# Every other split cast moved to ScalarE, and GpSimd's clears put behind the norm, in a decoder layer

## The chip, the cores and the metric

One core of one Trainium2 chip runs the whole kernel. The metric is the device time of one execution in microseconds (us), as the median of several runs. In the profile's rows PE is TensorE's matmuls and PEld its weight loads, DVE is VectorE, ACT is ScalarE, POOL is GpSimd and SP is SyncE, which issues most DMAs.

## The reference

A decoder layer on x of 2048 rows by 256 columns, in three sublayers, each added to x after a layer norm of x:

```
x = x + causal_self_attention(norm(x))            # one head of 256
x = x + cross_attention(norm(x), ctx, mask)       # 16 heads of 16, 1601 context rows, biases
x = x + ffn_block(norm(x))                        # 16-head causal attention behind a second
                                                  # norm, then a mixture of 16 experts, top 2
```

The two 16-head stages compute q = (x Wq + bq) / 4, k = x Wk + bk, scores q k', a softmax, and its product with v.

## The kernel before

The work is staged: cross-attention keys, self-attention, cross-attention queries and heads, causal heads, experts. Each engine has its own program, in order, and semaphores join them.

**The split.** The 16-head scores are computed with bf16 matmuls, but the keys and queries have to be held to nearly f32. So each key or query tile of 128 rows by 512 columns is split into three bf16 parts: first = bf16(full), second = bf16(full - first), third = bf16((full - first) - second). There are 32 items: 0 to 7 are the cross keys (`ck`, the last two only 65 columns wide), 8 to 15 the cross queries (`cq`), 16 to 31 the causal stage's keys and queries (`f`, with `fk` and `fq`). An item passes through five engines:

- TensorE (`pe_split`, L216): two f32 matmuls into one of four PSUM banks.
- ScalarE (`act_split`, L230): evacuates the bank twice, as f32 to `s_full` and as bf16 to part 0, each with a bias. It first waits until the DMA of item n-4 has landed (`part_out`), since there are `SB` = 4 buffers.
- VectorE (`dve_split`): L241 subtracts part 0 from `s_full` into `s_rest`; L244 casts `s_rest` to bf16, part 1. At the cross keys two statistics of the first norm (L267) follow each item.
- GpSimd (`pool_split`, L250): `s_rest` minus part 1, part 2.
- SyncE (`sp_split`, L257): one DMA takes the three parts to DRAM.

From DRAM they come back in another layout: `load_keys` (L997) and `load_q` (L1004) issue seven DMAs each into `k_mem` and `qm_mem`. Beside the seven rows of parts stand three rows (partitions 96 to 98) for a shift: keys hold -1 there, queries hold zeros at first. `heads_clear` (L835) writes the -1 for one head, a DMA copies it to the others (`keys_minus_one`, L942), and `queries_clear` (L842) zeroes the three query buffers. TensorE's first score matmul (L592) waits for these and for the DMAs.

**The order around the causal stage.** VectorE: norm 3 (`dve_norm`: aggregates at L274, then 16 normalisations of 128x256, L281, from `h_sb` to `xn`), then the turn (`dve_turn`, L317: 16 evacuations of TensorE's transposes, PSUM to `xnT`, with the norm's weight and bias), then `dve_split` for `f`, then `dve_values` (L348: the values, PSUM plus a bias). TensorE: `pe_turn` (transposes, L304), `pe_split`, `pe_values` (L333), heads. GpSimd: `pool_rstd` (L290, L292), `heads_clear`, `queries_clear`, `pool_split`, `pool_bias` (L361, an addition over 128x4096). SyncE: `sp_split`, then `causal_sync` with the loads. GpSimd's program there reads:

```python
            pool_rstd(pool, 3, 2)
            pool.wait_ge(norms[3].rstd, 1)
            heads_clear(pool, C)
            pool.wait_ge(C.minus_one, 1)
            queries_clear(pool, C)
            pool.wait_ge(C.shift_clear, 3)
            pool_split(pool, split_range["f"])
```

At the cross queries the order is similar, but there GpSimd's clears come behind its split.

Of the kernel before, what the change touches and what calls it, by code (L numbers as in the profile page):

```python
# [23 lines left out]
ACT = mybir.ActivationFunctionType  # L24
# [4 lines left out]
NT = S // P  # L29
# [25 lines left out]
SB = 4  # L55
# [12 lines left out]
def decoder_program(nc, a):  # L68
    ctx = ExitStack()
    with ctx:  # L70
# [6 lines left out]
        def sem(name):  # L77
            return ctx.enter_context(nc.semaphore(name))
# [36 lines left out]
        s_rest = x_mem[:, 1, :].rearrange("p (r t) -> p r t", r=SB)  # L115
        s_parts = probsT_mem[:, 4096:4096 + SB * 3 * BANK // 2].bitcast(BF16)\
# [28 lines left out]
        vecT_done, vec_ready, ctxT_done, ctxT_ready = map(  # L145
            sem, ["vecT_done", "vec_ready", "ctxT_done", "ctxT_ready"])
        wT_done, wT_ready = sem("wT_done"), sem("wT_ready")
        part_mm, part_full, part_op, part_last = map(sem, ["part_mm", "part_full", "part_op", "part_last"])
        part_out = [sem(f"part_out{n}") for n in range(SB)]
        val_mm, val_ready = sem("val_mm"), sem("val_ready")  # L150

# [10 lines left out]
        norms = [Norm(n) for n in range(5)]  # L162
# [30 lines left out]
        split_items = []  # L193
# [11 lines left out]
        def vec(name, half):  # L205
            i = 2 * VECS.index(name) + half
            return vecs[:, i:i + 1]
# [11 lines left out]

        def act_split(act, items):

            for n in items:
                kind, h, c, w = split_items[n]
                act.wait_ge(part_mm, n + 1)
                if n >= SB:
                    act.wait_ge(part_out[n % SB], 16 * (n // SB))
                for out in (s_full[:, n % SB, 0:w], s_parts[:, n % SB, 0, 0:w]):
                    ins = act.activation(out, pS[:, n % 4, 0:w], ACT.Identity, bias=vec(split_vec[kind], h),  # L230
                                         scale=-0.25 if kind[1] == "q" else 1.0)
                ins.then_inc(part_full, 1)

        def dve_split(dve, items):
            for n in items:
                kind, h, c, w = split_items[n]
                rest = s_rest[:, n % SB, 0:w]
                dve.wait_ge(part_full, n + 1)
                if n >= SB:
                    dve.wait_ge(part_last, n - SB + 1)  # L240
                dve.tensor_tensor(rest, s_full[:, n % SB, 0:w], s_parts[:, n % SB, 0, 0:w], ALU.subtract)\  # L241
                   .then_inc(part_op, 1)
                dve.wait_ge(part_op, 2 * n + 1)
                dve.tensor_copy(s_parts[:, n % SB, 1, 0:w], rest).then_inc(part_op, 1)  # L244

        def pool_split(pool, items):
            for n in items:
                kind, h, c, w = split_items[n]
                pool.wait_ge(part_op, 2 * n + 2)
                pool.tensor_tensor(s_parts[:, n % SB, 2, 0:w], s_rest[:, n % SB, 0:w], s_parts[:, n % SB, 1, 0:w],  # L250
                                   ALU.subtract).then_inc(part_last, 1)

# [31 lines left out]
        def pool_rstd(pool, n, last):  # L284

            ln = norms[n]
            pool.wait_ge(ln.aggr, NT)
            if last is not None:
                pool.wait_ge(norms[last].xn, NT)
            pool.tensor_scalar(rstd[:, :], meanvar[:, :, 1], EPS, None, ALU.add).then_inc(ln.eps, 1)  # L290
            pool.wait_ge(ln.eps, 1)
            pool.tensor_tensor(rstd[:, :], rstd[:, :], half_neg[:, :], ALU.pow).then_inc(ln.rstd, 1)  # L292
# [64 lines left out]
        def pool_bias(pool, n, resid, norm):  # L357

            pool.wait_ge(bo_in, 16 * (n + 1))
            pool.wait_ge(norm.xn, NT)  # L360
            pool.tensor_tensor(resid, resid, bias_o[n].unsqueeze(1).to_broadcast([P, NT, D]), ALU.add)\  # L361
                .then_inc(bias_added, 1)
# [470 lines left out]
        def heads_clear(pool, st):  # L833

            pool.memset(st.keys[SHIFT_AT:SHIFT_AT + SHIFTS, 0, :], -1.0).then_inc(st.minus_one, 1)  # L835

        def queries_clear(pool, st):

            for n in range(3):
                if n:  # L840
                    pool.wait_ge(st.shift_clear, n)
                pool.memset(st.q[SHIFT_AT:SHIFT_AT + SHIFTS, n, :, :], 0.0).then_inc(st.shift_clear, 1)  # L842

        def pool_scale(pool):

            for t in range(NT):
                pool.wait_ge(scale_in[t % 2], 16 * (t // 2 + 1))
                if t:
                    pool.wait_ge(scale_done, t)
                pool.tensor_scalar(mask_rows[t % 2], mask_rows[t % 2], NEG_SCALE, None, ALU.mult)\  # L850
                    .then_inc(scale_done, 1)
            pool.wait_ge(scale_done, NT)
# [355 lines left out]
        def pool_tables(pool):  # L1208
            pool.wait_ge(val_ready, KC + 2 * NT)
            pool.memset(before, 1.0).then_inc(tri_ready, 1)  # L1210
            pool.memset(ones_sq, 1.0).then_inc(tri_ready, 1)
            pool.wait_ge(tri_ready, 1)
            pool.affine_select(out=before, in_=before, compare_op=ALU.is_gt, fill=0.0, base=0, pattern=[[1, P]],
                               channel_multiplier=-1).then_inc(tri_ready, 1)
# [261 lines left out]
        @block.gpsimd  # L1476
        def _(pool):
            pool.memset(ident[:, :], 0.0).then_inc(ident_ready, 1)
            pool.memset(half_neg[:, :], -0.5).then_inc(half_ready, 1)
            pool.memset(causal[:, :], 0.0).then_inc(causal_ready, 1)  # L1480
            pool.wait_ge(ident_ready, 1)
            pool.affine_select(out=ident[:, :], in_=ident[:, :], compare_op=ALU.not_equal, fill=1.0, base=0,
                               pattern=[[-1, P]], channel_multiplier=1).then_inc(ident_ready, 1)
            pool.memset(v_aug[:, :, :, :], 1.0).then_inc(vones_ready, 1)
            pool.wait_ge(causal_ready, 1)

            pool.affine_select(out=causal[:, S - P:S + P], in_=causal[:, S - P:S + P], compare_op=ALU.is_ge,
                               fill=CAUSAL, base=0, pattern=[[-1, 2 * P]], channel_multiplier=1).then_inc(causal_ready, 1)
            pool_split(pool, split_range["ck"])
            pool.memset(v_a[:, :, D:D + 1], 1.0).then_inc(vones_ready, 1)  # L1490
            pool.wait_ge(half_ready, 1)
            pool_rstd(pool, 0, None)
            pool.wait_ge(norms[0].rstd, 1)
            pool.wait_ge(wT_done, 3)
            heads_clear(pool, B)
            pool.wait_ge(B.minus_one, 1)
            pool_scale(pool)
            pool_rstd(pool, 1, 0)
            pool_split(pool, split_range["cq"])
            pool.wait_ge(part_last, N_CK + N_CQ)  # L1500
            queries_clear(pool, B)
            heads_pool(pool, B)
            pool.wait_ge(norms[2].rstd, NQB)
            pool_rstd(pool, 3, 2)
            pool.wait_ge(norms[3].rstd, 1)
            heads_clear(pool, C)
            pool.wait_ge(C.minus_one, 1)
            queries_clear(pool, C)
            pool.wait_ge(C.shift_clear, 3)
            pool_split(pool, split_range["f"])  # L1510
            pool_bias(pool, 1, h_sb, norms[3])
            pool_tables(pool)
            pool.wait_ge(tri_ready, 3)
            heads_pool(pool, C)
            moe_pool(pool)
# [74 lines left out]
        @block.scalar  # L1590
        def _(act):
            act.wait_ge(vec_ready, 2)
            act_split(act, split_range["ck"])
            for j in range(8):
                h, c = j % 2, j // 2
                act.wait_ge(qa_mm, 2 * j + 1)
                act.activation(qT[:, h, c * BANK:(c + 1) * BANK], pS[:, (2 * j) % 4, :], ACT.Copy,
                               scale=-1.0 / 16.0).then_inc(qa_q, 1)
            act_values(act, val_range["a"])
            attention_a_act(act)  # L1600
            act_split(act, split_range["cq"])
            heads_act(act, B)
            act_split(act, split_range["f"])
            heads_act(act, C)
            moe_act(act)
# [5 lines left out]
        def _(dve):  # L1611
# [18 lines left out]
            for n in split_range["ck"]:  # L1630
                dve_split(dve, [n])
                for t in (2 * n, 2 * n + 1):
                    dve_stats(dve, 0, t, x_sb)
# [17 lines left out]
            dve_norm(dve, 1, x_sb, xn)  # L1651
            dve_turn(dve, 1)
            dve_split(dve, split_range["cq"])

            dve.memset(pV[:, :], 0.0).then_inc(pv_clear, 1)
# [32 lines left out]
```

## Time and profile before

| | |
|---|---|
| time, median of 3 runs | 2167.06 us (2166.48 to 2168.41) |
| the profiled execution | 2167.46 us |
| its span | 2165.8 us |
| cross keys split, TensorE's first matmul to GpSimd's last third part | 15.9 to 36.0 us |
| cross queries split | 277.5 to 299.0 us |
| causal norm (L281) | 1205.8 to 1217.2 us |
| causal split | 1224.5 to 1261.9 us |
| first causal score matmul (L592) | 1280.7 us |

The span is what the profile covers; the execution's own time has a little more around it. Times of rows count from the span's start.

### The profile page before, as it was taken

The numbers are of one execution on the slowest core, as the hardware profiler recorded it, in microseconds if no ns is written. First come the engines' busy times: TensorE is split into PE (matmuls) and PEld (weight loads), VectorE is DVE, ScalarE is ACT, GpSimd is POOL, SyncE is SP. The second block draws the span as 40 slices with busy tenths as digits, with TensorE's granted clock in tenths as the row PEclk, the third lists the DMA queues.
The fourth block names the chain that finished last, engine by engine and source line by source line (L and its number), as shares of the span: only waits on it lengthen the run. The fifth ranks groups of instructions, "written<-read, shape, count | busy, mean of one in ns | idle before, by whom it ended". The sixth has DMA issues, their size and how long they took to land. (4 is left out here: it accounts for less than half of the span.)

```text
span 2165.8 us, 29066 instructions
## 1 busy us (share of the span) xinstructions
PE 1758.4 (81%) x9640; PEld 834.5 (39%) x9640; DVE 1452.4 (67%) x3924; ACT 1135.1 (52%) x1434; POOL 823.9 (38%) x542
## 2 busy tenths in 40 slices
PE   5889878878878878888787578999999984399990
PEld 4556522222322232223222244433333333288880
DVE  5232389999899999999993768888888815011112
ACT  1221115878777877887888225666656670022220
POOL 3056143666566656665666441101010002400005
PEclk9999967999999999999998779999999995699995
DMA  5966144353322432242210142110100011155534
GB/s 158 107 223 243 49 128 119 84 169 106 87 78 70 114 86 70 72 115 75 78 31 1 51 139 60 42 37 19 33 20 10 1 46 56 43 204 200 183 135 117
DMA packets 138248, 197.99 MB, mean 91 GB/s; under 512 B 15266, under 2 KB 108842, under 8 KB 138111
## 3 DMA queue, kind: packets, MB, share of 16 engines
q1 hardware_dynamic: 133758, 185.21, 29.4%
q0 software_dynamic: 4352, 11.09, 1.7%
q8 instruction: 70, 1.15, 0.2%
q14 instruction: 68, 0.55, 0.1%
HBM read 157.73 MB, written 39.69 MB: 91 GB/s over the span
## 5 line engine op out<-in xcount | busy, mean ns | idle before, releaser
L592 PE MATMUL pT<-k_mem,qm_mem 115*128 115x400 bf16 (+5 forms) x1112 | 379.5, 356 | 94.8 <-DVE xnT L750 69.7
L617 PE MATMUL pS<-qm_mem,k_mem 115*128 115x512 bf16 (+2 forms) x1472 | 427.1, 370 | 3.2 <-ACT probsT_mem L695 1.1
L705 ACT ACTIVATE probsT_mem<-probsT_mem 128x1024 f32<-128x1024 f32 (+1 forms) x416 | 415.5, 1052 | 0.0
L750 DVE CUSTOM_DVE_ANT_0 pT<-pT,k_mem 128x400 f32<-128x400 f32 (+1 forms) x688 | 395.8, 606 | 21.7 <-PE pT L592 21.5
L632 PE MATMUL pV<-probsT_mem,v_aug 128*17 128x512 f32 (+4 forms) x2944 | 370.6, 575 | 13.6 <-ACT probsT_mem L705 12.2
L888 POOL TENSOR_TENSOR probsT_mem<-probsT_mem,x_mem 128x1024 f32<-128x1024 f32 x128 | 303.1, 2368 | 163.2 <-ACT probsT_mem L693 158.2
L695 ACT ACTIVATE probsT_mem<-pS 128x1024 f32<-128x1024 f32 (+3 forms) x320 | 273.2, 896 | 151.0 <-PE pS L617 80.5
L693 ACT ACTIVATE probsT_mem<-pS 128x1024 f32<-128x1024 f32 (+1 forms) x208 | 213.0, 1024 | 158.0 <-PE pS L617 157.7
L592 PEld LDWEIGHTS pT<-k_mem,qm_mem 115*128 115x128 bf16 x1112 | 101.8, 98 | 413.8 <-DVE xnT L750 230.3
L888 POOL TENSOR_TENSOR probsT_mem<-probsT_mem,xnT 128x1024 f32<-128x1024 f32 (+1 forms) x80 | 189.2, 2365 | 111.5 <-ACT probsT_mem L693 107.0
L592 PE MATMUL pM<-k_mem,qm_mem 115*128 115x400 bf16 (+4 forms) x552 | 197.2, 357 | 42.4 <-DVE xnT L750 33.8
L750 DVE CUSTOM_DVE_ANT_0 pM<-pM,k_mem 128x400 f32<-128x400 f32 (+1 forms) x336 | 203.6, 606 | 9.9 <-PE pM L592 9.9
L617 PEld LDWEIGHTS pS<-qm_mem,k_mem 115*128 115x128 bf16 (+1 forms) x1472 | 141.3, 100 | 110.5 <-ACT probsT_mem L695 20.6
L753 DVE TENSOR_REDUCE x_mem<-pT 128x1 f32<-128x512 f32 x253 | 166.5, 684 | 23.1 <-PE pT L592 22.4
L767 DVE TENSOR_TENSOR probsT_mem<-pS,x_mem 128x1024 f32<-128x1024 f32 x128 | 156.5, 1223 | 12.1 <-PE pS L617 12.1
L750 DVE DVE_READ_ACCUMULATOR2_ANT xnT<- 128x1 f32 x1024 | 148.1, 145 | 0.0
L592 PEld LDWEIGHTS pM<-k_mem,qm_mem 115*128 115x128 bf16 x552 | 54.0, 98 | 210.9 <-DVE xnT L750 111.0
L902 POOL CAST x_mem<-x_mem 128x16 bf16<-128x16 f32 x16 | 3.5, 220 | 319.1 <-PE pT L592 132.9
L1275 PE MATMUL pS<-probsT_mem,k_mem 128*128 128x256 f32 x512 | 115.1, 384 | 1.2 <-DVE probsT_mem L1318 1.2
L1318 DVE TENSOR_SCALAR probsT_mem<-pT,vecs 128x256 f32<-128x256 f32 x32 | 15.9, 540 | 141.1 <-PE pT L1295 141.1
L767 DVE TENSOR_TENSOR probsT_mem<-pS,xnT 128x1024 f32<-128x1024 f32 (+1 forms) x80 | 98.0, 1224 | 12.4 <-PE pS L617 12.4
L850 POOL TENSOR_SCALAR k_mem<-k_mem 128x1601 f32<-128x1601 f32 x16 | 68.2, 4260 | 96.7 <-DMA k_mem<-in_mask_1x1xSxS_fk 96.5
(222 smaller groups left out, 2374.0 us busy)
## 6 DMA issues: line engine op xcount, KB each, us to landing
k_mem<-in_L_ffn_fc_w SPq DMA_DIRECT2D x32, 1024.0 KB, 8.2
k_mem<-mask SPq DMA_DIRECT2D x64, 400.5 KB, 3.2
k_mem<-mask SPq DMA_DIRECT2D x64, 400.0 KB, 3.2
k_mem<-in_mask_1x1xSxS_fk SPq DMA_DIRECT2D x16, 800.5 KB, 4.5
mask<-k_mem SPq DMA_DIRECT2D x16, 800.5 KB, 4.3
xnT<-mask SPq DMA_DIRECT2D x48, 256.0 KB, 3.5
qm_mem<-cq_parts SPq DMA_DIRECT2D x112, 64.0 KB, 2.9
k_mem<-fk_parts SPq DMA_DIRECT2D x112, 64.0 KB, 2.3
```

What stands on the lines that cost most here:

```text
L592: pe.matmul(y_bank(k)[:, 0:w], st.q[0:CROWS, n % 3, r, tq * P:(tq + 1) * P], st.keys[0:CROWS, GH * g + r, start:start + w], start=True, st ...
L617: mm = pe.matmul(pS[0:rows, r, 0:QB - off], st.keys[0:CROWS, GH * g + r, kt * P:kt * P + rows], st.q[0:CROWS, n % 3, r, off:QB], start=Tru ...
L632: mm = pe.matmul(pV[r * OW:r * OW + VW, off:QB], v_aug[0:rows, kt, GH * g + r, :], st.probs_of[0:rows, what % 4, r, off:QB], start=kt == 0 ...
L693: act.activation(out, pS[0:rows, 2 * what:2 * what + 2, :], ACT.Copy).then_inc(st.copied, 1)
L695: act.activation(out, pS[0:rows, 2 * what:2 * what + 2, 0:QB - off], ACT.Exp, scale=-1.0)\
L705: act.activation(out, out, ACT.Exp, scale=-1.0).then_inc(st.probs, 1)
L750: dve.tensor_tensor_reduce(scores, scores, mask, 1.0, FAR, ALU.add, ALU.min, out)\
L753: dve.tensor_reduce(out, scores, AX.X, ALU.min).then_inc(st.y_free[k % 3], 1)
L767: dve.tensor_tensor(st.probs_of[0:rows, slot % 4, 2:4, :], pS[0:rows, 2:4, :], mask_turned(kt)[0:rows, :].unsqueeze(1).to_broadcast([rows, ...
L850: pool.tensor_scalar(mask_rows[t % 2], mask_rows[t % 2], NEG_SCALE, None, ALU.mult)\
L888: pool.tensor_tensor(sums, sums, mask_turned(kt)[0:rows, :].unsqueeze(1).to_broadcast([rows, 2, QB]), ALU.add).then_inc(st.pool_added, 1)
L1275: mm = pe.matmul(pS[:, q, f % 2 * CAP:(f % 2 + 1) * CAP], w1_sb[:, j, b, f * P:(f + 1) * P], slot_xT[:, j, b, :], start=b == 0, stop=b == 1)
```

## The change

Two things. In the splits, VectorE keeps the second part's cast for even items; for odd items ScalarE does it (`act_second`), after it has evacuated the next item (the last item's cast follows at the end of the stage). The semaphore `part_op`, which counted VectorE's two operations an item, becomes `part_rest` for the subtraction and `part_second` for the cast, one for each engine. And GpSimd waits for all 16 normalisations of norm 3 before it does its clears for the causal stage.

```diff
-        part_mm, part_full, part_op, part_last = map(sem, ["part_mm", "part_full", "part_op", "part_last"])
+        part_mm, part_full, part_rest, part_last = map(sem, ["part_mm", "part_full", "part_rest", "part_last"])
+        part_second = [sem("part_second_d"), sem("part_second_a")]
...
+        def act_second(act, n):
+            w = split_items[n][3]
+            act.wait_ge(part_rest, n + 1)
+            act.activation(s_parts[:, n % SB, 1, 0:w], s_rest[:, n % SB, 0:w], ACT.Copy).then_inc(part_second[1], 1)
+
         def act_split(act, items):
...
                 ins.then_inc(part_full, 1)
+                if n % 2 == 0 and n > items[0]:
+                    act_second(act, n - 1)
+            act_second(act, items[-1])
 
         def dve_split(dve, items):
...
                 dve.tensor_tensor(rest, s_full[:, n % SB, 0:w], s_parts[:, n % SB, 0, 0:w], ALU.subtract)\
-                   .then_inc(part_op, 1)
-                dve.wait_ge(part_op, 2 * n + 1)
-                dve.tensor_copy(s_parts[:, n % SB, 1, 0:w], rest).then_inc(part_op, 1)
+                   .then_inc(part_rest, 1)
+                if n % 2 == 0:
+                    dve.wait_ge(part_rest, n + 1)
+                    dve.tensor_copy(s_parts[:, n % SB, 1, 0:w], rest).then_inc(part_second[0], 1)
 
         def pool_split(pool, items):
             for n in items:
                 kind, h, c, w = split_items[n]
-                pool.wait_ge(part_op, 2 * n + 2)
+                pool.wait_ge(part_second[n % 2], n // 2 + 1)
...
             pool.wait_ge(norms[3].rstd, 1)
+            pool.wait_ge(norms[3].xn, NT)
             heads_clear(pool, C)
```

## Rows read from the trace of the kernel before

**Rows 1.** The page, busy time of each engine.

```profile
PE 1758.4 (81%) x9640; PEld 834.5 (39%) x9640; DVE 1452.4 (67%) x3924; ACT 1135.1 (52%) x1434; POOL 823.9 (38%) x542
```

**Rows 2.** Timeline, causal norm to split: start us, us, engine, line, operation.

```profile
1205.72 1.80 POOL L835 MEMSET k_mem<- 3x2048 bf16 x1
1205.77 11.45 DVE L281 TENSOR_SCALAR x_mem<-h_mem,xnT,rstd 128x256 f32<-128x256 f32 x16 [3.52 <-POOL rstd L292]
1207.58 5.62 POOL L842 MEMSET qm_mem<- 3x2048 bf16 x3
...
1217.13 7.32 DVE L317 TENSOR_SCALAR xnT<-pS,vecs 128x256 f32<-128x256 f32 x16
...
1224.51 30.62 PE L216 MATMUL pS<-xnT,w_sb 128*128 128x512 f32 x64 [2.44 <-DVE xnT L317]
```

**Rows 3.** Timeline of VectorE, 1205 to 1212 us.

```profile
1205.77 7.58 DVE L281 TENSOR_SCALAR x_mem<-h_mem,xnT,rstd 128x256 f32<-128x256 f32 x4 [3.52 <-POOL rstd L292]
```

**Rows 4.** Timeline of VectorE, the norm before the cross queries.

```profile
267.43 5.26 DVE L281 TENSOR_SCALAR x_mem<-x_sb,xnT,rstd 128x256 f32<-128x256 f32 x16 [3.91 <-POOL rstd L292]
272.60 4.88 DVE L313 COPY xnT<-pS 128x512 f32<-128x512 f32 x8
```

**Rows 5.** All instructions of L348 (ns min/median/max, starts); GpSimd beside its last ones.

```profile
L348 DVE TENSOR_TENSOR v_aug<-pT,bias_v x29: 408/425/426, 37.3 to 1275.1; 128x256 f32<-128x256 f32 x28, 65x256 f32<-65x256 f32 x1
...
1267.82 8.84 POOL L361 TENSOR_TENSOR h_mem<-h_mem,w_sb 128x4096 f32<-128x4096 f32 x1 [5.96 <-DMA w_sb<-in_L_ffn_o_b]
```

**Rows 6.** Timeline of the causal split: its first item, then ScalarE's pace, then steady.

```profile
1230.35 0.43 DVE L244 CAST probsT_mem<-x_mem 128x512 bf16<-128x512 f32 x1
1230.92 1.16 POOL L250 TENSOR_TENSOR probsT_mem<-x_mem,probsT_mem 128x512 bf16<-128x512 f32 x1 [17.72 <-DVE probsT_mem L244]
...
1234.57 0.69 ACT L230 ACTIVATE x_mem<-pS,vecs 128x512 f32<-128x512 f32 x1 [0.45 <-PE pS L216]
...
1236.28 0.69 ACT L230 ACTIVATE x_mem<-pS,vecs 128x512 f32<-128x512 f32 x1 [0.45 <-PE pS L216]
...
1245.53 1.54 POOL L250 TENSOR_TENSOR probsT_mem<-x_mem,probsT_mem 128x512 bf16<-128x512 f32 x1 [0.36 <-DVE probsT_mem L244]
...
1247.27 0.68 DVE L241 TENSOR_TENSOR x_mem<-x_mem,probsT_mem 128x512 f32<-128x512 f32 x1
1247.43 1.54 POOL L250 TENSOR_TENSOR probsT_mem<-x_mem,probsT_mem 128x512 bf16<-128x512 f32 x1 [0.36 <-DVE probsT_mem L244]
...
1247.99 1.27 DVE L244 CAST probsT_mem<-x_mem 128x512 bf16<-128x512 f32 x1
...
1249.68 0.69 ACT L230 ACTIVATE x_mem<-pS,vecs 128x512 f32<-128x512 f32 x1 [0.62 <-DMA fk_parts<-probsT_mem]
```

**Rows 7.** Timeline, the split's last third part, and TensorE's first score matmul.

```profile
1260.71 1.15 POOL L250 TENSOR_TENSOR probsT_mem<-x_mem,probsT_mem 128x512 bf16<-128x512 f32 x1 [0.36 <-DVE probsT_mem L244]
...
1280.69 0.37 PE L592 MATMUL pT<-k_mem,qm_mem 115*128 115x128 bf16 x2 [5.63 <-DMA qm_mem<-fq_parts]
```

**Rows 8.** Timeline of TensorE, the first score matmul behind the cross queries.

```profile
301.01 0.82 PE L592 MATMUL pT<-k_mem,qm_mem 115*128 115x400 bf16 x2 [7.55 <-POOL qm_mem L842]
```

**Rows 9.** Timelines of VectorE, GpSimd and TensorE at the cross keys.

```profile
28.44 0.74 DVE L267 BATCH_NORM_STATS2 xnT<-x_sb 128x6 f32<-128x256 f32 x2
29.10 1.20 DVE L241 TENSOR_TENSOR x_mem<-x_mem,probsT_mem 128x512 f32<-128x512 f32 x1
...
28.60 1.16 POOL L250 TENSOR_TENSOR probsT_mem<-x_mem,probsT_mem 128x512 bf16<-128x512 f32 x1 [1.09 <-DVE probsT_mem L244]
...
37.80 12.08 PE L333 MATMUL pT<-w_sb,xnT 128*128 128x256 f32 x44 [8.72 <-DVE v_aug L348]
```

**Rows 10.** ScalarE's groups by line and shape: count | busy us, mean ns | idle before.

```profile
L1597 ACT ACTIVATE qm_mem<-pS 128x512 f32<-128x512 f32 x8 | 4.8, 597 | 52.0 <-PE pS L1558 52.0
...
L230 ACT ACT_TABLE_LOAD x1 | 1.3, 1283 | 18.0 <-PE pS L216 18.0
```

**Rows 11.** Busy time of each engine in a stretch: us, engines, PEclk, DMA share, GB/s.

```profile
1230.00:1232.00 2.00, 2.00 (x5) 0.88 (x5) 0.74 (x2) 0.87 (x2) 1.08 (x1) 0.91 0.00 0
```

## The prediction

> **What bounds the kernel now.** I read the page first: no engine is busy all the time (TensorE 81%, VectorE 67%, ScalarE 52%, GpSimd 38%) [rows 1], so a share of busy time says nothing about a change that touches some 70 of 2166 us. I then went by stage, with the timeline by engine around the three places where keys and queries are split (16 to 36 us for the cross keys, 281 to 299 us for the cross queries, 1228 to 1262 us for the causal stage), and asked in each what ends last.
>
> At the causal stage the norm comes first. VectorE's 16 normalisations (L281) take 11.45 us, from 1205.77 [rows 2]. The same 16 on the same shapes took 5.26 us before the cross queries, where GpSimd was idle [rows 4]. The difference has a place: GpSimd's four clears start 0.05 us ahead of the norm, at 1205.72, take 1.80 us (L835) and 5.62 us for three (L842) [rows 2], and in that time only four normalisations get through, in 7.58 us [rows 3]. One per clear: the two engines shut each other out and take turns. VectorE is in order, so the turn (L317) waits for the whole norm and starts at 1217.13; it runs 7.32 us without a gap, and TensorE's first split matmul waits for its last piece, at 1224.51 [rows 2].
>
> In the split the same exclusion sets the pace. VectorE's cast takes 0.43 us alone and GpSimd's subtraction 1.16 us; in the steady part they show 1.27 and 1.54 [rows 6]. The cast that starts at 1247.99 ends at 1249.26, 0.29 us after the GpSimd subtraction from 1247.43 to 1248.97; that one in turn began while VectorE's subtraction (1247.27 to 1247.95) was running. So the three run one behind the other, and GpSimd starts an item every 1.90 us (1245.53, 1247.43) [rows 6]. TensorE could give one every 1.72 us, as ScalarE's starts at 1234.57 and 1236.28 show, each waiting for TensorE [rows 6]. A second limit lies at the same 1.90: there are four buffers, and ScalarE starts item n+4 when the DMA of item n has landed, 2.61 us after GpSimd's end (1247.07 to 1249.68, wait ended by the DMA) [rows 6].
>
> What follows inherits the time. After the causal split the DMAs that gather keys and queries stand behind the last split, and the first score matmul waits for the last of them, 5.63 us idle [rows 7]. After the cross queries TensorE waits for GpSimd's first query clear [rows 8], which is queued behind the last split. After the cross keys TensorE sits 8.72 us until VectorE comes out of its split loop [rows 9]. Nothing here is tied to a fixed hour, so a microsecond won in any of the three reaches the end.
>
> **The change part by part.** *The clears' wait.* GpSimd now waits for all 16 normalisations before its four clears. The norm should then go as at 267.43: its turn begins 5.17 us after it (267.43 to 272.60 [rows 4]) in place of 11.36 (1205.77 to 1217.13 [rows 2]). That is -6.2 us on the path. Behind the waiting GpSimd stand the clears and the causal split's third parts. The clears need 1.80 + 5.62 = 7.4 us [rows 2] from 1211.0, so they end at 1218.5; the turn ends at 1210.9 + 7.3 = 1218.3, and GpSimd's first split item comes 6.4 us after the turn's end as now (1224.5 to 1230.92 [rows 2, 6]), at 1224.7. So GpSimd is in time by 6 us, and so is the copy of the -1 rows, which SyncE issues behind the split.
>
> The cover is the turn, and the question is whether the clears now hold up the turn. Bounds: nothing, or the four stalls again, +6.2. The nearest row is the value stage: VectorE's L348 reads PSUM and writes SBUF, as the turn does, and all its 29 runs lie between 408 and 426 ns, although a good half of the last ones run beside GpSimd's 8.84 us bias addition [rows 5]. The norm, the stalled one, reads and writes SBUF. I take nothing.
>
> *Half the casts on ScalarE.* For each odd item VectorE's cast goes, and ScalarE casts instead, after it has evacuated the next (even) item. ScalarE's cast of 512 columns doesn't stand in the trace; the nearest rows are its plain copy of 512 columns, 597 ns [rows 10], and its evacuation with a bias, 0.69 us [rows 6]. I take 0.60 us, with 0.59 and 0.69 as bounds. Copy and Identity need no table change: in the first split's stage one load of 1283 ns stands under L230 and none under the Copy of L1597 [rows 10].
>
> The pace is then a ring over four buffers. Follow an odd item n. ScalarE starts n+1 when its own buffer has landed, which is one GpSimd step after n's: VectorE's cast of the even item still ends 0.29 after GpSimd's subtraction of the odd one, GpSimd starts 0.07 later and runs 1.54 beside VectorE's next subtraction, so 1.90. ScalarE's two evacuations of n+1 occupy it for 1.18 (a step of 1.72 less its 0.45 idle is 1.27, and one operation overlaps the next by about 0.1 [rows 6]), the cast takes 0.60, GpSimd starts 0.09 later and runs 1.16, and the DMA lands 2.61 later: 1.90 + 1.18 + 0.60 + 0.09 + 1.16 + 2.61 = 7.54 us for four items. Now it is 4 x 1.90 = 7.60. What VectorE gives up, the longer way by ScalarE takes back. Bounds: with GpSimd's step uncontended (0.36 + 1.16 = 1.52 in place of 1.90) the ring takes 7.16, with GpSimd at 1.54 on the odd item too and the cast at 0.69 it takes 8.01; so -0.44 to +0.41 a turn. The causal split has about three such turns behind its start, the cross queries one. I take -0.2 us (-1.3 to +1.2) and -0.2 us (-0.5 to +0.4).
>
> The cross keys are another loop, as VectorE also does two statistics per item there. Now: GpSimd's 1.16 from 28.60 ends at 29.76, VectorE's subtraction, held off until then, ends 0.54 behind it, at 30.30 (it shows 1.20) [rows 9], the cast takes 0.43 [rows 6], and two hand-overs make 0.1: 2.23 an item, 4.46 a pair. After: behind the even item's GpSimd the odd subtraction 0.54, two statistics 0.66 (28.44 to 29.10) [rows 9] while ScalarE casts in 0.60, the next subtraction 0.54, GpSimd 1.07 (1.16 less the 0.09 of its start), the even cast's rest 0.29, 0.09, GpSimd 1.16: 4.35, so -0.11 a pair; three pairs and the two short items give -0.5 us. Bounds: without the wait for the even subtraction -0.54 a pair more, -2.0 in all; with ScalarE's cast behind the statistics in place of beside them +0.6 a pair, +1.5.
>
> The Trainium skill bears on this: by "SBUF — State Buffer", section "Who interferes with whom", the port pair that VectorE and GpSimd share is an exclusive lock, held for the whole instruction, and ScalarE waits for nobody's port. By that, the trace's 1.27 for a cast of 0.43 [rows 6] is a lock waited for, and the casts given to ScalarE leave it altogether. Were the lock the only limit, the time would be that of the first rival below, 2156.8.
>
> *Sum.* -6.2 - 0.2 - 0.2 - 0.5 = -7.1 us. The profiled execution took 2167.46 us (its span 2165.8 and 1.66 around it), so 2160.4; it lies 0.4 above the median of 2167.06, so I predict 2160.0. TensorE's clock is a term I leave at zero: its granted clock was at its lower level, 1.2 GHz, when the causal split began, and came up only from 1230 to 1232, at 0.91 in the mean [rows 11]. The 16 items take TensorE 30.62 us [rows 2] where 16 x 1.72 would be 27.5, so the start at the lower level costs 3.1, some 1.6 for each of two items; should it rise one item sooner or later, that is 1.6 either way.
>
> **Rivals.** *The splits go at TensorE's pace.* If ScalarE's cast doesn't lengthen the ring, the 1.90 falls to 1.72: 0.18 on some twelve items at the causal stage (-2.2), five at the cross queries (-0.9), and about -1.0 at the cross keys. With the norm -10.3: 2156.8. For it: the operations that shut each other out now sum, for a pair of items, to two subtractions, one cast and two GpSimd subtractions, 2 x 0.54 + 0.29 + 2 x 1.07 = 3.5 us, 1.76 an item. Against it: the ring counted above, in which the odd item waits for the next one's evacuation.
>
> *The stalls only move.* The clears hold up four pieces of the turn as they held up four normalisations. The -6.2 is gone, and -0.9 is left: 2166.2. For it: both read a scalar per partition from SBUF, which L348 doesn't. Against it: L348's even times.
>
> *ScalarE holds the ring up (slower).* Its queue is in order: the cast waits for VectorE's subtraction, and the next evacuation, with TensorE's bank behind it, waits for the cast. If the odd subtraction has to stand behind a whole GpSimd operation (+1.16) and GpSimd behind the next subtraction (+0.38), the ring takes 7.54 + 1.54 = 9.08, +1.48 for four items; over 32 items, eight turns, +11.8, against -6.2: +5.6, 2172.7. It makes the kernel slower by more than 0.2% from 1.3 us a turn. For it: subtractions of 1.20 [rows 9]. Against it: in the steady part at 1247 they take 0.68 [rows 6], and the subtraction is ready 0.5 us before ScalarE is.
>
> *Table loads.* If Copy and Identity changed tables, 16 casts would cost two loads each, 32 x 1.28 = +41 us, 2201; the rows speak against it [rows 10].
>
> **How the numbers follow.** Forecast 0.60 (its own range 2157.5 to 2162.5), TensorE's pace 0.15, stalls moved 0.14, ScalarE holding up 0.09, tables 0.02. 0.2% is 4.3 us, about what can be told from no change here, so faster means under 2162.7: the first two but for a tail of the forecast, 0.72. Within 0.2% lie the moved stalls and the mild end of ScalarE's holding up, 0.19; slower 0.09. For 8 in 10 the range takes in the first rival with a clock that rises sooner (2156.8 - 1.6, some 2155.4) and the moved stalls (2166.2), leaving out the slow ones.
>
> **What would show it.** In the profile after: L281 from the causal norm at 5.3 us for 16; the four clears beside L317, and L317 still at 7.3; the causal split's first matmul 12.5 us behind the norm's start, not 18.7; no L244 of 1.27 on odd items, a ScalarE cast near 0.6; GpSimd's steps uneven, but the last one about 30 us behind the first, as now (1230.92 to 1260.71 [rows 6, 7]). The forecast is wrong if L317 shows instructions far above 0.53 or if the time from TensorE's first split matmul to GpSimd's last split moves by more than 2 us.

## The result and the profile after

| | before | after |
|---|---|---|
| median of four executions each | 2166.77 us (2165.96 to 2168.41) | 2156.00 us (2151.68 to 2157.78) |
| the profiled execution, its span | 2167.46 us, 2165.8 us | 2157.78 us, 2156.2 us |

The ratio is 0.9946, with a 95% interval of 0.9929 to 0.9964. The kernel is faster, as forecast, but by more: 10.8 us between the medians, where 7.1 were summed up from the trace. By that ratio the 2167.06 us shown before become 2155.4 us, the low end of the range given for 8 in 10; this and the 2156.00 both lie under the forecast's own range of 2157.5 to 2162.5. A repeat in another set of runs (below) gave 2157.36 us, ratio 0.9956 (0.9942 to 0.9970).

The page's first row is the one that answers to [rows 1]. VectorE's busy time fell by 14.8 us and ScalarE's rose by 7.1; TensorE, which does the same work, is 3.3 us shorter. That last number is the first sign of the clock.

```profile
PE 1755.1 (81%) x9640; PEld 834.0 (39%) x9640; DVE 1437.6 (67%) x3908; ACT 1142.2 (53%) x1450; POOL 821.0 (38%) x542
```

**The norm.** Timeline of GpSimd, VectorE and TensorE at the causal stage (start us, us, engine, line, operation, and in brackets the idle time before it and what ended it). It answers to [rows 2].

```profile
1204.24 5.26 DVE L291 TENSOR_SCALAR x_mem<-h_mem,xnT,rstd 128x256 f32<-128x256 f32 x16 [3.52 <-POOL rstd L302]
1209.41 7.32 DVE L327 TENSOR_SCALAR xnT<-pS,vecs 128x256 f32<-128x256 f32 x16
1209.62 1.80 POOL L845 MEMSET k_mem<- 3x2048 bf16 x1 [5.49 <-DVE x_mem L291]
1211.48 5.51 POOL L852 MEMSET qm_mem<- 3x2048 bf16 x3
1216.79 29.43 PE L217 MATMUL pS<-xnT,w_sb 128*128 128x512 f32 x64 [2.73 <-DVE xnT L327]
```

The norm takes 5.26 us in place of 11.45. The clears now lie beside the turn (L327), which still takes 7.32 us. Beside the norm the four clears took 1.80 + 5.62 = 7.42 us [rows 2] and beside the turn they take 7.31, so it was VectorE that was held off there, and hardly GpSimd. The first split matmul comes 12.55 us behind the norm's start (1216.79 - 1204.24) in place of 18.74.

**The steady split.** Timelines of ScalarE, VectorE and GpSimd there, for [rows 6], with GpSimd's last third parts and the first score matmul, for [rows 7].

```profile
1234.85 3.10 POOL L260 TENSOR_TENSOR probsT_mem<-x_mem,probsT_mem 128x512 bf16<-128x512 f32 x2 [0.36 <-DVE probsT_mem L254]
...
1239.01 0.69 ACT L236 ACTIVATE x_mem<-pS,vecs 128x512 f32<-128x512 f32 x1 [0.58 <-DMA fk_parts<-probsT_mem]
1240.16 0.63 ACT L226 ACTIVATE probsT_mem<-x_mem 128x512 bf16<-128x512 f32 x1
1240.87 1.15 POOL L260 TENSOR_TENSOR probsT_mem<-x_mem,probsT_mem 128x512 bf16<-128x512 f32 x1 [1.41 <-ACT probsT_mem L226]
1241.03 1.27 DVE L254 CAST probsT_mem<-x_mem 128x512 bf16<-128x512 f32 x1
1242.38 3.10 POOL L260 TENSOR_TENSOR probsT_mem<-x_mem,probsT_mem 128x512 bf16<-128x512 f32 x2 [0.36 <-DVE probsT_mem L254]
...
1249.91 2.65 POOL L260 TENSOR_TENSOR probsT_mem<-x_mem,probsT_mem 128x512 bf16<-128x512 f32 x2 [0.36 <-DVE probsT_mem L254]
...
1271.52 0.37 PE L602 MATMUL pT<-k_mem,qm_mem 115*128 115x128 bf16 x2 [6.65 <-DMA qm_mem<-fq_parts]
```

The pattern repeats every four items: from 1234.85 to 1242.38 and on to 1249.91, 7.53 us each, where it was 7.60. In every turn of it GpSimd waits once for ScalarE's cast (1.41 us at 1240.87), and ScalarE, ahead of that cast, has waited for a DMA to free its buffer (0.58 us at 1239.01). The first score matmul again waits for the loads.

**The other two splits.** Timelines of TensorE behind the cross queries (for [rows 8]) and of VectorE, ScalarE and TensorE at the cross keys (for [rows 9]).

```profile
277.85 15.94 PE L217 MATMUL pS<-xnT,w_sb 128*128 128x512 f32 x32 [0.96 <-DVE xnT L323]
300.80 0.82 PE L602 MATMUL pT<-k_mem,qm_mem 115*128 115x400 bf16 x2 [7.01 <-POOL qm_mem L852]
```

```profile
28.67 0.74 DVE L277 BATCH_NORM_STATS2 xnT<-x_sb 128x6 f32<-128x256 f32 x2
28.78 0.63 ACT L226 ACTIVATE probsT_mem<-x_mem 128x512 bf16<-128x512 f32 x1 [0.60 <-DVE x_mem L250]
29.33 0.67 DVE L250 TENSOR_TENSOR x_mem<-x_mem,probsT_mem 128x512 f32<-128x512 f32 x1
38.26 12.02 PE L343 MATMUL pT<-w_sb,xnT 128*128 128x256 f32 x44 [8.34 <-DVE v_aug L358]
```

From the first split matmul to the first score matmul the cross queries take 22.95 us (300.80 - 277.85) in place of 23.48. At the cross keys ScalarE casts beside VectorE's statistics, as worked out, and TensorE's wait falls from 8.72 to 8.34 us.

**What the sum had not.** Two stretches of TensorE went faster, although nothing was changed in them. First the timeline of the cross heads' last projection, before and after:

```profile
1186.85 6.63 PE L667 MATMUL pT<-w_sb,h_mem 128*128 128x256 f32 x16 [0.73 <-issue]
```

```profile
1186.83 5.12 PE L677 MATMUL pT<-w_sb,h_mem 128*128 128x256 f32 x16 [0.73 <-issue]
```

Then busy time by stretch, before and after, at this projection and at the causal split's start; the number behind the five engines' busy times is the granted clock, as a share of 2.4 GHz.

```profile
1188.00:1190.00 2.00, 2.00 (x7) 1.55 (x6) 0.00 (x0) 0.00 (x0) 0.00 (x0) 0.50 0.00 0
1190.00:1192.00 2.00, 2.00 (x6) 1.64 (x5) 0.69 (x1) 0.00 (x0) 0.00 (x0) 0.50 0.00 0
1192.00:1194.00 2.00, 1.49 (x5) 0.88 (x4) 0.48 (x1) 0.00 (x0) 0.00 (x0) 0.80 0.00 0
...
1226.00:1228.00 2.00, 2.00 (x3) 0.66 (x2) 0.00 (x0) 0.00 (x0) 0.00 (x0) 0.50 0.00 0
1228.00:1230.00 2.00, 2.00 (x4) 0.88 (x3) 0.38 (x1) 1.27 (x2) 0.00 (x0) 0.50 0.00 0
```

```profile
1188.00:1190.00 2.00, 2.00 (x7) 1.62 (x6) 0.00 (x0) 0.00 (x0) 0.00 (x0) 0.57 0.00 0
1190.00:1192.00 2.00, 1.95 (x10) 1.37 (x8) 0.70 (x2) 0.00 (x0) 0.00 (x0) 1.00 0.00 0
...
1216.00:1218.00 2.00, 1.21 (x2) 0.63 (x3) 0.73 (x2) 0.00 (x0) 0.99 (x1) 0.76 0.00 0
1218.00:1220.00 2.00, 2.00 (x3) 0.68 (x2) 0.00 (x0) 0.00 (x0) 0.00 (x0) 0.50 0.03 8
1220.00:1222.00 2.00, 2.00 (x5) 0.91 (x4) 0.31 (x1) 1.26 (x2) 0.00 (x0) 0.89 0.00 0
```

The projection starts at the same hour, within 0.02 us, and takes 1.51 us less, because the clock comes to its upper level around 1190 and not past 1192. The causal split's matmuls take 29.43 us in place of 30.62: the clock dips to 0.50 behind the turn and is up again between 1220 and 1222, some 4 us into the split, where before it was up some 6 us into it, between 1230 and 1232 [rows 11].

Stage by stage, in us between the starts of the rows named (each the first of its line in its stage); every column is one profiled execution:

| from, to | before | after | forecast |
|---|---|---|---|
| span's start to first split matmul | 15.89 | 16.73 | 0 |
| first split matmul, cross keys, to norm aggregates | 20.25 | 19.85 | -0.5 |
| on to the cross-query split's first matmul | 241.39 | 241.27 | 0 |
| to first score matmul | 23.48 | 22.95 | -0.2 |
| to the last projection | 885.84 | 886.03 | 0 |
| to the causal norm | 18.92 | 17.41 | 0 |
| to the causal split's first matmul | 18.74 | 12.55 | -6.2 |
| to first causal score matmul | 56.18 | 54.73 | -0.2 |
| to the span's end | 885.11 | 884.68 | 0 |

The column differences add up to -9.6 us, which is the span's 2165.8 to 2156.2.

### The profile page after: what moved, and what is told of

Read it like the earlier page. It is cut to its first block and busy times, and to the rows that moved or that the text cites. A ratio compares the mean times of both kernels' runs of the same rounds, so it can differ in the third digit from the quotient of the medians.

```text
span 2156.2 us, 29067 instructions
## 1 busy us (share of the span) xinstructions
PE 1755.1 (81%) x9640; PEld 834.0 (39%) x9640; DVE 1437.6 (67%) x3908; ACT 1142.2 (53%) x1450; POOL 821.0 (38%) x542
## 5 line engine op out<-in xcount | busy, mean ns | idle before, releaser
L760 DVE DVE_READ_ACCUMULATOR2_ANT xnT<- 128x1 f32 x1024 | 143.6, 140 | 0.0
L777 DVE TENSOR_TENSOR probsT_mem<-pS,xnT 128x1024 f32<-128x1024 f32 (+1 forms) x80 | 97.7, 1222 | 12.7 <-PE pS L627 12.7
L1320 ACT ACTIVATE probsT_mem<-pS,qm_mem 128x256 f32<-128x256 f32 x128 | 52.8, 471 | 99.2 <-PE pS L1285 99.1
```

The source lines that it names most:

```text
L760: dve.tensor_tensor_reduce(scores, scores, mask, 1.0, FAR, ALU.add, ALU.min, out)\
L777: dve.tensor_tensor(st.probs_of[0:rows, slot % 4, 2:4, :], pS[0:rows, 2:4, :], mask_turned(kt)[0:rows, :].unsqueeze(1).to_broadcast([rows, ...
```

## The experiments

Theory A: the norm's stall is one large term, the loop over four part buffers takes back what the casts save, and the rest of the gain comes where TensorE's clock rises. The rivals have it that the casts, or nothing but the first term, made the difference; in the later runs each expectation says for itself what theory B is. The runs were made on three chips, and those on one chip share their executions of the kernel before: 2166.53 us for the first four below; 2166.93 for five buffers without the casts, the whole change with transposes at the causal split, and five buffers with transposes at three places; 2166.12 for the clears' wait with transposes, and four buffers with transposes at three places.

**The clears' wait alone** (the kernel before, with one line):

```diff
             pool.wait_ge(norms[3].rstd, 1)
+            pool.wait_ge(norms[3].xn, NT)
             heads_clear(pool, C)
```

> Clears' wait alone, casts as before. Theory A (the norm's stalls are the change's one large term, the rest of the measured gain is where TensorE's clock rises): norm 5.3 us for 16 in place of 11.45, the turn at 7.3, time about -6.2 us, 2160 to 2161, with up to 3 us more or less by the clock, which shows as a different start of the causal split or of the last projection. Theory B (the casts give more than was counted): -6.2 here too, but some 4 us behind the whole change.

Measured: 2159.28 us, ratio 0.9965 (0.9952 to 0.9979), 1.9 us behind the whole change run beside it, where theory B wanted some 4. Timelines of VectorE and TensorE:

```profile
1205.52 5.26 DVE L281 TENSOR_SCALAR x_mem<-h_mem,xnT,rstd 128x256 f32<-128x256 f32 x16 [3.52 <-POOL rstd L292]
...
1218.06 30.32 PE L216 MATMUL pS<-xnT,w_sb 128*128 128x512 f32 x64 [2.44 <-DVE xnT L317]
```

Norm to split is 12.54 us, as in the whole change; the causal split's matmuls (30.32 us) and the projection (6.65 us) stay about as they were before.

**The casts alone** (the change without that line):

```diff
-            pool.wait_ge(norms[3].xn, NT)
```

> Casts on ScalarE alone, clears beside the norm as before. Theory A (a ring over four buffers takes back what VectorE gives up): -1.2 us against before, as the three split stages of the changed kernel's profile show together (-0.4, -0.5, -0.3), so 2165 to 2166; the causal split's steady part at 7.53 us for four items against 7.60. Theory B (the casts carry the rest of the measured gain): -4 us or more, 2163 or less.

Measured: 2163.88 us, ratio 0.9988 (0.9979 to 0.9997). That is -2.65 us, between the -1.2 of theory A and the -4 of theory B, so the time decides for neither and the stages have to.

```profile
1220.26 30.27 PE L217 MATMUL pS<-xnT,w_sb 128*128 128x512 f32 x64 [2.44 <-DVE xnT L327]
```

Norm to split is 18.74 us, as before. The cross keys give 0.41 us (20.25 to 19.84), and from the causal split's first matmul to GpSimd's last third part it is 36.66 us, with 37.35 before and 37.06 with the clears' wait alone, whose matmuls (30.32 us) took as long as here (30.27). So the casts are worth about 0.4 us there, and 0.2 up to the first score matmul (55.95 us with the clears' wait alone, 55.72 here). Steady, four items take 7.53 us, as theory A had it. The largest gain of this trace, 2.47 us at the cross queries, comes with split matmuls of 14.00 us in place of 15.93, and so with the clock, which differs there between executions (see the last section). The two parts' medians add up: -7.25 and -2.65 us make -9.9, against -9.2 for the whole change beside them.

**The whole change again:**

> The changed kernel once more, beside the others on one chip. Theory A: its level is the sum of the two parts, -6.2 and -1.2, with a spread of some us from run to run by TensorE's clock: 2157 to 2160. Theory B: 2156 again, some 4 us ahead of the clears' wait alone. In its profile the stretches that differ from the first profile of this kernel are those in which the granted clock differs.

Measured: 2157.36 us (2155.56 to 2158.49), ratio 0.9956. Its trace shows what the first one showed: the projection 5.12 us, the causal split's matmuls 29.43 us, 12.55 us from norm to split. So the sooner rise at these two places stands in both traces of this kernel and is not the chance of one execution.

**Five part buffers** (the whole change, with a fifth buffer for the parts; `s_full` and `s_rest` keep four):

```diff
+PB = 5
...
-            .rearrange("p (r c t) -> p r c t", r=SB, c=3)
+            .rearrange("p (r c t) -> p r c t", r=PB, c=3)
...
+                if n >= PB:
+                    act.wait_ge(part_out[n % PB], 16 * (n // PB))
                 if n >= SB:
-                    act.wait_ge(part_out[n % SB], 16 * (n // SB))
+                    act.wait_ge(part_rest, n - SB + 1)
```

> The whole change with five buffers in place of four for the three parts (the f32 buffers and banks stay at four), so that ScalarE waits for the DMA of five items before. Theory A (the ring over four buffers sets the pace): the causal split goes at TensorE's 1.72 us an item, its last third part some 33.3 us behind the first matmul in place of 35.8 (-2.4), the cross queries -1, the cross keys unchanged: 3 us ahead of the whole change. Theory B (VectorE and GpSimd shutting each other out set it): no more than 1 us ahead.

Measured: 2154.46 us, ratio 0.9944 (0.9930 to 0.9958), 2.9 us under the whole change. Timelines of GpSimd in the steady part and of ScalarE:

```profile
1237.28 1.27 POOL L263 TENSOR_TENSOR probsT_mem<-x_mem,probsT_mem 128x512 bf16<-128x512 f32 x1 [0.29 <-ACT probsT_mem L227]
1238.91 1.53 POOL L263 TENSOR_TENSOR probsT_mem<-x_mem,probsT_mem 128x512 bf16<-128x512 f32 x1 [0.36 <-DVE probsT_mem L257]
1240.71 1.30 POOL L263 TENSOR_TENSOR probsT_mem<-x_mem,probsT_mem 128x512 bf16<-128x512 f32 x1 [0.27 <-ACT probsT_mem L227]
...
1228.55 0.69 ACT L239 ACTIVATE x_mem<-pS,vecs 128x512 f32<-128x512 f32 x1 [0.45 <-PE pS L218]
1231.98 0.69 ACT L239 ACTIVATE x_mem<-pS,vecs 128x512 f32<-128x512 f32 x1 [0.45 <-PE pS L218]
```

A pair of items takes 3.43 us (1237.28 to 1240.71), 1.72 an item: TensorE's pace, the first rival's, and ScalarE now waits for TensorE once in each pair. The pause of 1.4 us for ScalarE is gone. From the split's first matmul to its last third part it is 33.96 us, where theory A had 33.3. So it was the four buffers that kept the casts from paying.

**Five part buffers without the casts** (the clears' wait, all casts on VectorE, and the same fifth buffer):

> The clears' wait and five part buffers, with all casts still on VectorE. Theory A (before the change VectorE and GpSimd, which run one behind the other, set the 1.90 us an item; the four buffers only happen to give the same): GpSimd still starts an item every 1.90 us, and the time is that of the clears' wait alone, 2159.3, within 1 us. Theory B (the ring over four buffers set the 1.90 us): GpSimd starts an item every 1.72 us, and the time falls by 2 to 3 us, to about 2156.5; then the fifth buffer alone does what the casts need it for, and moving the casts is worth nothing in the steady part.

Measured: 2160.86 us, ratio 0.9973 (0.9963 to 0.9983), 1.6 us above the 2159.3 expected but on another chip; the interval overlaps that of the clears' wait alone. GpSimd's timeline:

```profile
1245.45 1.54 POOL L253 TENSOR_TENSOR probsT_mem<-x_mem,probsT_mem 128x512 bf16<-128x512 f32 x1 [0.36 <-DVE probsT_mem L247]
1247.35 1.54 POOL L253 TENSOR_TENSOR probsT_mem<-x_mem,probsT_mem 128x512 bf16<-128x512 f32 x1 [0.37 <-DVE probsT_mem L247]
```

Still 1.90 us an item, as theory A had it. Before the change there were two limits of the same length, VectorE and GpSimd in turn and the buffers. Taking away the first leaves 7.53 / 4 = 1.88, taking away the second 1.90, taking away both 1.72.

**TensorE kept busy ahead of the causal split** (the whole change, with transposes whose results nobody reads):

```diff
+        def pe_warm(pe, bank, count):
+            for k in range(count):
+                pe.transpose(bank, ident[:, :], ident[:, :])
...
+            pe_warm(pe, pV[:, 0:P], 64)
             pe_turn(pe, 2, 3, xn)
+            pe_warm(pe, pV[:, 0:P], 12)
```

> The changed kernel, with TensorE given 64 idle transposes ahead of the causal turn's own and 12 behind them; their results are overwritten and nothing waits for them but TensorE itself. Theory A (a part of the gain is only where TensorE's granted clock rises): TensorE is busy through the norm, so the clock is at its upper level when the causal split's first matmul starts. The 64 split matmuls, 29.43 us in the changed kernel and 30.62 before, take 27.5 to 28 us, and from the first split matmul to the first score matmul it is about 53 us in place of 54.7: some 1.5 to 2 us faster than the changed kernel run beside it in the other comparison (2157.4), so about 2155.5. Theory B (the clock at a stage's start costs nothing, since the ring over the four part buffers catches up): the split matmuls are shorter, but the first score matmul comes as late as before, and the time stays at 2157.4.

Measured: 2159.11 us, ratio 0.9964 (0.9950 to 0.9977). The five executions lie far apart, at 2151.72 (the profiled one) and 2157.79 to 2159.72. Timelines of TensorE, with the cross-query split's matmuls, and of ScalarE:

```profile
277.01 14.00 PE L217 MATMUL pS<-xnT,w_sb 128*128 128x512 f32 x32 [0.79 <-DVE xnT L327]
...
1210.64 27.73 PE L217 MATMUL pS<-xnT,w_sb 128*128 128x512 f32 x64 [1.29 <-DVE xnT L331]
...
1238.69 0.69 ACT L236 ACTIVATE x_mem<-pS,vecs 128x512 f32<-128x512 f32 x1 [2.62 <-DMA fq_parts<-probsT_mem]
```

The clock is up from the first matmul, and 27.73 us is what the theory gave. But it wasn't held up through the norm: the 64 transposes ahead of the turn were over at 1192.78 us, the turn's own began 6.10 us later, and from 1198 to 1206 the granted clock was 0.50. It rose during the turn's second half, between 1206 and 1208; this run doesn't tell what either group of idle transposes did by itself. The first score matmul comes only 0.41 us sooner behind it (54.32 against 54.73 us), because ScalarE once waits 2.62 us and GpSimd with it 2.56, some 1.2 more than in the other turns of the loop. A load of instructions (0.02 MB, between 1235 and 1237 us) stands just there; whether it is the cause is taken up with the next run. As a time this run decides nothing.

**The same with all casts on VectorE** (the clears' wait alone, and these transposes):

> The clears' wait alone, all casts on VectorE, with the idle transposes at the causal turn (64 ahead of it, 12 behind). It measures the disputed term by itself, without the casts. Theory A: the split matmuls take about 27.7 us in place of 30.3; GpSimd's first item comes some 1.7 us sooner, and the first three steps between its items, 2.43, 2.24 and 2.03 us with the clock at its lower level, fall to 1.90; so from the first split matmul to the first score matmul it is about 53.3 us in place of 55.95, and the time is about 2156.7 against 2159.3. Theory B: the later items wait for VectorE and GpSimd anyway, so that stage keeps its 55.9 and the time its 2159.3.

Measured: 2158.51 us (2156.20 to 2162.72), ratio 0.9968 (0.9956 to 0.9980), no less than without them. In its trace the matmuls take 27.73 us and the stage 54.32 in place of 55.95, -1.6 of the 2.6 expected. Here too one turn of the loop is late, behind a load of instructions between 1240 and 1243 us; in the whole change's trace that load falls between 1215 and 1225 us, ahead of the steady part. In these two traces it comes some 25 us behind the split's first matmul, in the other nine at most 8.1 us behind it, and none of the nine has such a late turn. That speaks for it as the cause, but no run moves the load alone. TensorE's matmuls and ScalarE's wait in the late turn:

```profile
1217.43 27.73 PE L216 MATMUL pS<-xnT,w_sb 128*128 128x512 f32 x64 [0.66 <-DVE xnT L321]
...
1245.41 0.69 ACT L230 ACTIVATE x_mem<-pS,vecs 128x512 f32<-128x512 f32 x1 [2.27 <-DMA fq_parts<-probsT_mem]
```

So the traced stages shrink in both kernels when the clock is up, and the medians of both don't show it. Where the untraced executions lose it again is open.

**TensorE kept busy at three places**, with four buffers and with five: also ahead of the turn for the cross queries and inside the last turn, ahead of the experts' router.

```diff
+                if n == 3 and p == 4:
+                    pe_warm(pe, pV[:, 0:P], 30)
...
             pe_turn(pe, 3, N_EXPERTS, h_sb)
+            pe_warm(pe, pV[:, 0:P], 12)
...
+            pe_warm(pe, pT[:, 0, 0:P], 36)
             pe_turn(pe, 1, 1, xn)
+            pe_warm(pe, pT[:, 0, 0:P], 4)
```

> The changed kernel (four part buffers) with the idle transposes for TensorE at the same three places as in the kernel with five buffers: ahead of the turn for the cross queries, at the causal turn, and ahead of the expert stage. Theory A (TensorE's clock at a stage's start is a term of its own): from the first split matmul to the first score matmul 21.0 us in place of 22.95 at the cross queries and 53.0 to 54.3 in place of 54.7 at the causal stage, and 92.8 in place of 96.1 from the causal heads' last projection to the experts' first matmul; together about 2150 to 2152. Theory B (the gains of the kernel with five buffers and idle transposes need the fifth buffer; with four, ScalarE's wait for its buffer takes them back): only the router's 3.3 us stay, about 2154.

Measured with four buffers: 2149.55 us (2144.22 to 2153.23), ratio 0.9926 (0.9914 to 0.9938). Cross queries 21.01 us, causal split to scores 53.07, last projection to experts 92.79, all as theory A had them. The causal split's matmuls are 1.70 us shorter than in the whole change (29.43 to 27.73), and its first score matmul comes 1.66 us sooner behind them (54.73 to 53.07): without a late turn, the loop over four buffers passes the clock's gain on as well.

> The kernel with five part buffers, with idle transposes for TensorE at three places: ahead of the turn for the cross queries (36, and 4 behind it), at the causal turn (64 and 12), and in the last turn, ahead of the expert stage (30 and 12). Theory A: with five buffers the split goes at TensorE's pace, so a clock that is up from the start is worth its whole 1.9 us at the causal split; at the cross queries nothing or up to 2 us, as the clock was already up there in the profile of five buffers (14.00 us for the split matmuls); in the expert stage the router's matmuls, 13.2 us at the lower level, fall towards 7 us, and the end comes up to 6 us sooner. Together 2146 to 2152.5, against 2154.5 with five buffers alone. Theory B (TensorE's clock sets nothing at these places): 2154.5, within 1 us.

Measured with five: 2148.01 us, ratio 0.9917 (0.9904 to 0.9931), the lowest median here, though its interval overlaps the one with four buffers; 6.5 us under five buffers alone, which ran on another chip. Timelines of TensorE at the router's matmuls, after and with five buffers and the transposes:

```profile
1790.06 13.42 PE L1263 MATMUL pM<-w_sb,xnT 128*128 128x16 f32 x64 [2.67 <-issue]
```

```profile
1782.67 10.04 PE L1273 MATMUL pM<-w_sb,xnT 128*128 128x16 f32 x64 [1.22 <-issue]
```

The router gains 3.4 us, not the 6 that were the most expected: with TensorE busy all the while, the granted clock is 1.00 up to 1786 us, 0.70 in the next 2 us, and 0.50 behind that, so the second half of the router's matmuls runs at the lower level again. From the causal split's first matmul to the first score matmul it is 51.11 us, with 52.89 for five buffers alone: 1.78 us, while the matmuls got 1.70 shorter (29.43 to 27.73). With five buffers too the clock's gain comes through whole.

## Why the prediction came out as it did

*The norm* was forecast at -6.2 us and measured at -6.19, in every trace with the new wait and in none without. That the clears beside the norm were what it cost is shown by the clears' wait alone; that one normalisation got through for each clear stands in the trace before [rows 3].

*The turn as cover.* L327 keeps its 7.32 us beside the clears, so the second rival (the stalls only move) is out. The row of L348, argued from at 426 ns at most [rows 5], was the right one to go by. The Trainium skill says this as a rule: in "SBUF — State Buffer", section "Who interferes with whom", a VectorE instruction with at most one SBUF input, outside the two-port modes, doesn't contend with GpSimd. The turn reads its tile from PSUM, and this trace agrees.

*The cross keys*: -0.5 forecast, -0.40 measured.

*The loop over four buffers*: 7.54 us for four items forecast, 7.53 measured, with a cast of 0.63 where 0.60 was taken. The fifth buffer shows that it was this loop that held the first rival off. That the time came out near this rival's 2156.8 is chance: its mechanism, 1.72 us an item, isn't there with four buffers. ScalarE's in-order queue, the slow rival, has its wait (0.77 us at most ahead of a full-width cast at the cross keys, 0.99 ahead of the last cast of each of the other two splits), but it never came to the 1.3 us a turn from which it would have decided. No table load was added.

*The causal split and the cross queries*: -0.2 us each forecast. From the causal split's first matmul to GpSimd's last third part it is -1.58 us (37.35 to 35.77), of which 1.19 is in TensorE's own matmuls; that leaves about the 0.4 us which the casts alone show. Up to the first score matmul, which is what the sum counts, the casts alone show the 0.2 that was forecast. The cross queries came to -0.53, just past the bound of -0.5, with TensorE's matmuls as long as before (15.93 and 15.94); that term was some 0.3 us too small.

*The step that failed* is "TensorE's clock is a term I leave at zero". It was -1.5 us at the cross heads' last projection, a place the prediction didn't look at, and about -1.2 at the causal split (the stage's -1.45 less the casts' 0.2, and as much as TensorE's matmuls there got shorter), where its bound of 1.6 either way was of the right size. Together that is 2.7 us of the 9.6 in the trace, a little more than the 2.5 that the sum of 7.1 lacks; what else the table shows beside the forecast nearly cancels (the start +0.84, the stretch to the end -0.43, the cross queries -0.3). The trace before held the rows for it: the clock stood at 0.50 at both starts. The prediction took the hour at which the clock rises as given, and it moved at two places where TensorE's own work is as it was. The projection's gain appears in all seven traces with the casts on ScalarE (17.40 to 18.23 us from projection to norm) and in none of the four without (18.92 or 18.93), whether the clears wait or not; the causal split's 29.43 us only in the three traces with both parts and nothing ahead of the split. Why the clock rises sooner in just these isn't shown.

The rest, from the profiled 2157.78 to the median of 2156.00, is spread between executions: 2151.68 to 2157.78 for this kernel, with a mean granted clock of 0.935 in the fastest and 0.930 in the others. The repeat's 2157.36 us lies 2.6 from the 2160.0 forecast, the first set's 2156.00 lies 4.0 from it.

## What to carry to other kernels

When two engines of a loop exclude each other, count the loop over the buffers as well before you move work to a third: here taking away either limit alone was worth 0.02 us an item or nothing, and both together 0.18. Where a stage begins with TensorE at its lower clock, put the clock into the sum as a term with bounds, at every such place that lies behind the change: here a rise that moved was worth 1.2 and 1.5 us at two places where TensorE's own work didn't change, and why it moved is open. To find out what a slow start costs, give TensorE idle work ahead of it in a kernel of its own, and look whether the loop behind it passes the gain on.

## What the runs showed of the hardware

**The clock differs between executions where the program doesn't.** Up to the cross-query split the whole change and the run with transposes at the causal turn are the same program for every engine. Yet its matmuls take 15.94 us in the one trace and 14.00 in the other, and its stage 22.95 and 21.01 us. Of the nine traces without transposes ahead of it, of whatever kernel, five show 15.88 to 16.13 us and four 14.00. The Trainium skill, "TensorE: Matmul & The Clock Gate", section "What's actually happening", says that the count of matmuls at the lower level at a start varies from run to run of one kernel; these traces agree, and put 1.9 us on it. The cross heads, 886 us long, differ likewise (886.03 and 882.40 us in the same two traces). Here are two stretches of 59 us that begin 236 us behind the stage's first score matmul, of the kernel before and of the run with transposes:

```profile
537.01:596.01 59.00, 49.91 (x283) 18.79 (x282) 52.76 (x154) 43.93 (x53) 34.75 (x20) 0.94 0.31 86
```

```profile
534.02:593.02 59.00, 47.42 (x284) 18.54 (x280) 54.04 (x159) 43.27 (x52) 34.19 (x20) 1.00 0.34 93
```

The clock dips inside the first (0.94 in the mean) and not in the second. So a trace of one execution carries some 2 to 4 us that belong to no edit; terms of a tenth of that are read from stages, not from times.

**An idle TensorE costs more than idle work.** Some 158 transposes that nobody reads, at three places, made the kernel faster by about 0.3%: from 0.9956 to 0.9926 with four buffers and from 0.9944 to 0.9917 with five, each against the kernel before on its own chip. The causal place alone didn't show in the medians.
